# One opening stage in place of four: adjacency, diagonal, normalized x and projection together

## The chip, the cores and the metric

One Trainium2 chip, one of its cores. The metric is the device time of one execution in microseconds (us). Five engines work beside each other, each on its own queue of instructions: TensorE (PE; its weight loads are PEld), VectorE (DVE), ScalarE (ACT), GpSimd (POOL) and SyncE (SP), which here only issues transfers. They wait for one another by semaphores.

## The reference, cut to what matters

The whole program is two graph layers, each with a mixture of experts behind it. The change touches only what comes ahead of the first softmax of the first graph layer.

```python
# x: (2048, 256) float32; adj: (2048, 2048) int32, 0 or 1; W: (256, 256)
h = _layernorm(x)                                  # per row of x
Wh = h @ W.T
norms = jnp.linalg.norm(Wh, axis=1, keepdims=True)
sim = Wh @ Wh.T / (norms * norms.T + EPS)
mask = (adj > 0) | jnp.eye(N, dtype=bool)
alpha = jax.nn.softmax(jnp.where(mask, sim, -jnp.inf), axis=1)
x = x + alpha @ Wh
```

What must exist before the similarities start: the mask, turned (adjT, with ones on its diagonal); Wh and its transpose, each as a float16 high part and a float16 remainder (the low part), which are multiplied as three products; and the norms of the rows of Wh twice, as a column (norm_col, one row of Wh per partition) and as a row (norm_row, the same in every partition).

## The kernel before, in words

2048 rows are 16 tiles of 128; the constants are P = 128, T = 16, D = 256, KD = 2 halves of D, and G = 4 groups of GN = 512 rows, TG = 4 tiles each. Each helper opens a block, in which each engine has its own list of instructions; a block ends with a barrier of all engines. In the order of time:

- make_identities (lines 104 to 121): the two identity matrices and a matrix of ones.
- transpose_adjacency (336 to 402). SP loads 16 tiles of adj, 1 MB each, into three buffers (line 357), and x behind them (358). VectorE makes a float16 mask of each (371), PE turns it by 16 transposes into a PSUM tile of two banks, two of these in turns (391), and the two halves are copied out by ScalarE (400) and VectorE (365). VectorE's order is: mask of tile t, then the copy of tile t-1. Behind all tiles VectorE sets the diagonal, first 16 copies to diag (378), then 16 maxima with the identity (381). diag is read again in the second graph layer.
- normalize_and_turn (208 to 326) and split_transposed_weights (171 to 205), in one block. VectorE makes the statistics of 16 tiles (232), a chain of small steps on 128x16 (237 to 251, with ScalarE's root at 307), then for each tile the normalized float32 tile (274), PE turns it in float32 (297), ScalarE rounds it to hT_hi (323) and VectorE makes the remainder hT_lo (260). W is turned and split likewise behind it.
- project_gnn (405 to 494). Per tile PE makes Wh (matmul3, six matmuls of 256 columns), ScalarE squares it with a sum along the row (458) and rounds it (460), VectorE makes the remainder (485). Then per group and half d the transpose of Wh (six matmuls of 512 columns), squared (468), rounded (469), with its remainder (493); the squares are summed over partitions by float32 matmuls with the matrix of ones (448), which gives the row of norms. Two roots end it (473, 475).
- cosine_attention (497 to 631), not touched: it starts with a table load of ScalarE (576) and goes over 64 tiles of similarities.

POOL sets the identity matrix and nothing else in these stages. matmul3 is at line 329; its three matmuls carry lines 331 to 333 wherever it is called.

Of the kernel before, what the change touches and what calls it, by code (L numbers as in the profile page):

```python
# [98 lines left out]
def past(i, n):  # L99

    return not isinstance(i, int) or i >= n


def make_identities(nc, ident, ident16, ones):
    with ExitStack() as ctx:
        s = Scope(nc, ctx, "id_")
        cleared, done = s.sem("cleared"), s.sem("done")
        block = ctx.enter_context(nc.Block())

        @block.gpsimd  # L110
        def _(pool):
            pool.memset(ident[:, :], 0.0).then_inc(cleared, 1)
            pool.wait_ge(cleared, 1)
            pool.affine_select(out=ident[:, :], in_=ident[:, :], compare_op=ALU.not_equal, fill=1.0, base=0,
                               pattern=[[-1, P]], channel_multiplier=1).then_inc(done, 1)

        @block.vector
        def _(dve):
            dve.memset(ones[:, :], 1.0)
            dve.wait_ge(done, 1)  # L120
            dve.tensor_copy(ident16[:, :], ident[:, :])
# [214 lines left out]
def transpose_adjacency(nc, adj, ident16, adjT, diag, x, x_in):  # L336

    NB, RB = 2, 3  # L340
    with ExitStack() as ctx:
        s = Scope(nc, ctx, "adj_")
        raw = [s.sb(f"raw{i}", [P, N], I32) for i in range(RB)]
        mask = [s.sb(f"mask{i}", [P, N], F16) for i in range(NB)]
        flipped = [s.ps(f"flipped{i}", [P, T, P], F16) for i in range(NB)]
        loaded = [s.sem(f"loaded{i}") for i in range(RB)]
        masked, turned, act_out, dve_out, kept = (s.sem(n) for n in ("masked", "turned", "act_out", "dve_out", "kept"))
        x_loaded = s.sem("x_loaded")
        half = T // 2
        block = ctx.enter_context(nc.Block())  # L350

        @block.sync
        def _(sp):
            for t in range(T):
                if t >= RB:
                    sp.wait_ge(masked, t - RB + 1)
                sp.dma_start(raw[t % RB][:, :], adj[t * P:(t + 1) * P, :]).then_inc(loaded[t % RB], 16)
            sp.dma_start(x, x_in).then_inc(x_loaded, 16)
            sp.wait_ge(x_loaded, 16)

        @block.vector
        def _(dve):
            def out(t, p):
                dve.wait_ge(turned, t + 1)
                dve.tensor_copy(adjT[:, half:T, ds(t * P, P)], flipped[p][:, half:T, :]).then_inc(dve_out, 1)

            for t in range(T):
                dve.wait_ge(loaded[t % RB], 16 * (t // RB + 1))
                if t >= NB:
                    dve.wait_ge(turned, t - NB + 1)  # L370
                dve.tensor_scalar(mask[t % NB][:, :], raw[t % RB][:, :], 0, None, ALU.is_gt).then_inc(masked, 1)
                if t >= 1:
                    out(t - 1, (t - 1) % NB)
            out(T - 1, (T - 1) % NB)
            dve.wait_ge(act_out, T)
            dve.wait_ge(dve_out, T)
            each(dve, T, 4, lambda c, _:
                dve.tensor_copy(diag[:, ds(c, 1), :], adjT[:, ds(c, 1), ds(c * P, P)]).then_inc(kept, 1))
            dve.wait_ge(kept, T)
            each(dve, T, 4, lambda c, _:  # L380
                dve.tensor_tensor(adjT[:, ds(c, 1), ds(c * P, P)], diag[:, ds(c, 1), :], ident16[:, :].unsqueeze(1), ALU.max))

        @block.tensor
        def _(pe):
            def step(t, p):
                pe.wait_ge(masked, t + 1)
                if past(t, NB):
                    pe.wait_ge(act_out, t - NB + 1)
                    pe.wait_ge(dve_out, t - NB + 1)
                for c in range(T):  # L390
                    last = pe.transpose(flipped[p][:, c, :], mask[p][:, c * P:(c + 1) * P], ident16[:, :])
                last.then_inc(turned, 1)

            each(pe, T, NB, step)

        @block.scalar
        def _(act):
            def step(t, p):
                act.wait_ge(turned, t + 1)
                act.activation(adjT[:, 0:half, ds(t * P, P)], flipped[p][:, 0:half, :], ACT.Copy).then_inc(act_out, 1)  # L400

            each(act, T, NB, step)


def project_gnn(nc, hT, WT, wh_hi, wh_lo, whT_hi, whT_lo, norm_row, norm_col, ones):


    NB = 2
    with ExitStack() as ctx:
        s = Scope(nc, ctx, "wh_")  # L410
        junk = [s.sb(f"junk{i}", [P, D]) for i in range(NB)]
        squares = s.sb("squares", [P, T])
        sqT = [[s.sb(f"sqT{b}{d}", [P, GN]) for d in range(KD)] for b in range(2)]
        prod = [s.ps(f"prod{i}", [P, 512]) for i in range(NB)]
        prodT = [s.ps(f"prodT{i}", [P, GN]) for i in range(KD)]
        sums = s.ps("sums", [P, GN])
        made, sq_done, hi_done, lo_done = (s.sem(n) for n in ("made", "sq", "hi", "lo"))
        madeT, sqT_done, hiT_done, loT_done, sums_done, sums_out = (
            s.sem(n) for n in ("madeT", "sqT", "hiT", "loT", "sums", "sums_out"))
        (hT_hi, hT_lo), (WT_hi, WT_lo) = hT, WT  # L420
        block = ctx.enter_context(nc.Block())

        @block.tensor
        def _(pe):
            def tile(t, p):
                p = p % NB
                if past(t, NB):
                    pe.wait_ge(lo_done, t - NB + 1)
                for k in range(KD):
                    last = matmul3(pe, prod[p][:, 0:D], hT_hi[:, k, ds(t * P, P)], hT_lo[:, k, ds(t * P, P)],  # L430
                                   WT_hi[:, k, :], WT_lo[:, k, :], k == 0, k == KD - 1)
                last.then_inc(made, 1)

            each(pe, T, 2 * NB, tile)
            for g in range(G):
                for d in range(KD):
                    if g:
                        pe.wait_ge(loT_done, KD * (g - 1) + d + 1)
                    for k in range(KD):
                        dd, gg = slice(d * P, (d + 1) * P), slice(g * GN, (g + 1) * GN)  # L440
                        last = matmul3(pe, prodT[d][:, :], WT_hi[:, k, dd], WT_lo[:, k, dd],
                                       hT_hi[:, k, gg], hT_lo[:, k, gg], k == 0, k == KD - 1)
                    last.then_inc(madeT, 1)
                if g:
                    pe.wait_ge(sums_out, g)
                for d in range(KD):
                    pe.wait_ge(sqT_done, KD * g + d + 1)
                    last = pe.matmul(sums[:, :], lhsT=ones[:, :], rhs=sqT[g % 2][d][:, :], start=d == 0, stop=d == KD - 1)
                last.then_inc(sums_done, 1)

        @block.scalar
        def _(act):
            def tile(t, p):
                p = p % NB
                act.wait_ge(made, t + 1)
                if past(t, NB):
                    act.wait_ge(sq_done, t - NB + 1)
                act.activation(junk[p][:, :], prod[p][:, 0:D], ACT.Square, scale=UNWS,
                               accum_out=squares[:, ds(t, 1)]).then_inc(sq_done, 1)
                act.activation(wh_hi[:, ds(t, 1), 0:D], prod[p][:, 0:D].unsqueeze(1), ACT.Copy, scale=UNWS).then_inc(hi_done, 1)  # L460

            each(act, T, 2 * NB, tile)
            for g in range(G):
                for d in range(KD):
                    act.wait_ge(madeT, KD * g + d + 1)
                    if g >= 2:
                        act.wait_ge(sums_done, g - 1)
                    act.activation(sqT[g % 2][d][:, :], prodT[d][:, :], ACT.Square, scale=UNWS).then_inc(sqT_done, 1)
                    act.activation(whT_hi[:, d, g * GN:(g + 1) * GN], prodT[d][:, :], ACT.Copy, scale=UNWS).then_inc(hiT_done, 1)
                act.wait_ge(sums_done, g + 1)  # L470
                act.activation(norm_row[:, g * GN:(g + 1) * GN], sums[:, :], ACT.Copy).then_inc(sums_out, 1)
# [1833 lines left out]
```

## Time and profile before

| | us |
|---|---|
| median of 3 runs (2089.74 to 2090.21) | 2090.11 |
| the profiled execution | 2090.4 |
| its span, first to last instruction | 2088.7 |
| busy PE / DVE / ACT / POOL over the span | 1746.5 / 1377.7 / 1163.7 / 640.2 |

```profile
## 2 busy tenths in 40 slices
PE   5499974488888748868499999999999976699996
PEld 4246652267777514724146666666566654355554
DVE  5545555267777697557477777777777644688886
ACT  3386642156655452044268888888888851343332
POOL 0036640500000240032246666666666630000000
PEclk7599985599999988969789999999999977799998
DMA  9030000556666220033711120110110000000001
```

Each slice is 52 us, each digit the busy share in tenths; PEclk is the granted clock of TensorE in tenths of full speed (2.4 GHz; the other level is 1.2 GHz). The first two and a half slices are the stages that the change touches. Rows of a timeline give the start and the length in us, the engine, the line, what is written from what, how many instructions were merged, and in brackets how long the engine stood idle before and what released it.

### The profile page before, as it was taken

What the parts mean: (1) busy time and instruction counts of PE and PEld (TensorE: products, weight loads), DVE (VectorE), ACT (ScalarE), POOL (GpSimd) and SP (SyncE); (2) the same over time, 40 slices, a digit from 0 to 9 for tenths busy, and PEclk for the clock granted to TensorE, in tenths of its full rate; (3) what the DMA queues carried; (4) which work ended last, traced back from release to release, by engine and by line L of the source; (5) the groups of instructions that cost most, each with busy time, mean ns of one, the idle gap of its engine ahead of it and who ended that gap; (6) DMA issues with size and microseconds to landing.
All of it is one profiled execution on the core that took longest, in us unless ns stands there. A gap on an engine that the chain in (4) does not pass through costs nothing. (4 is left out here: it accounts for less than half of the span.)

```text
span 2088.7 us, 43741 instructions
## 1 busy us (share of the span) xinstructions
PE 1746.5 (84%) x15589; PEld 1110.4 (53%) x15589; DVE 1377.7 (66%) x2686; ACT 1163.7 (56%) x2157; POOL 640.2 (31%) x631
## 2 busy tenths in 40 slices
PE   5499974488888748868499999999999976699996
PEld 4246652267777514724146666666566654355554
DVE  5545555267777697557477777777777644688886
ACT  3386642156655452044268888888888851343332
POOL 0036640500000240032246666666666630000000
PEclk7599985599999988969789999999999977799998
DMA  9030000556666220033711120110110000000001
GB/s 362 5 116 1 1 2 8 189 170 205 208 211 210 65 66 5 7 72 80 243 43 35 53 72 14 42 43 2 42 42 2 2 1 0 1 0 0 0 0 41
DMA packets 89346, 139.08 MB, mean 67 GB/s; under 512 B 18600, under 2 KB 70896, under 8 KB 85744
## 3 DMA queue, kind: packets, MB, share of 16 engines
q1 hardware_dynamic: 83920, 116.09, 17.1%
q10 hardware_dynamic: 2208, 12.63, 2.2%
q0 software_dynamic: 3072, 8.39, 1.2%
q8 instruction: 93, 1.52, 0.3%
q14 instruction: 53, 0.43, 0.1%
HBM read 101.77 MB, written 30.98 MB: 64 GB/s over the span
## 5 line engine op out<-in xcount | busy, mean ns | idle before, releaser
L1894 POOL TENSOR_TENSOR att_p_lo<-att_prob,att_p_hi 128x512 f16<-128x512 f32 x342 | 394.5, 1155 | 269.0 <-ACT att_p_hi L1870 257.8
L1908 DVE TENSOR_REDUCE att_part<-att_probe 128x1 f32<-128x512 f32 x488 | 336.9, 691 | 173.2 <-PE att_probe L1804 173.2
L1869 ACT ACTIVATE att_prob<-att_score 128x512 f32<-128x512 f32 x342 | 204.7, 598 | 65.6 <-PE att_score L1796 26.3
L1823 PE MATMUL att_out<-a1m_v,att_p_hi 128*128 128x65 f16 x2048 | 238.6, 192 | 0.6 <-POOL att_p_lo L1894 0.6
L1825 PE MATMUL att_out<-a1m_v,att_p_lo 128*128 128x65 f16 x2048 | 238.0, 194 | 0.0
L1824 PE MATMUL att_out<-a1m_v,att_p_hi 128*128 128x64 f16 x2048 | 236.6, 191 | 0.0
L1823 PEld LDWEIGHTS att_out<-a1m_v,att_p_hi 128*128 128x128 f16 x2048 | 192.0, 97 | 61.9 <-POOL att_p_lo L1894 0.9
L1824 PEld LDWEIGHTS att_out<-a1m_v,att_p_hi 128*128 128x128 f16 x2048 | 190.0, 97 | 57.1
L1870 ACT ACTIVATE att_p_hi<-att_score 128x512 f16<-128x512 f32 x342 | 203.0, 594 | 0.0
L1794 PE MATMUL att_score<-a1m_qk 97*128 97x512 f16 x512 | 195.6, 382 | 4.6 <-DMA a1m_qk<-att_rows 4.6
L1795 PE MATMUL att_score<-a1m_qk 96*128 96x512 f16 x512 | 195.0, 381 | 0.0
L1796 PE MATMUL att_score<-a1m_qk 96*128 96x512 f16 x512 | 193.8, 379 | 0.0
L1825 PEld LDWEIGHTS att_out<-a1m_v,att_p_lo 128*128 128x128 f16 x2048 | 188.3, 96 | 0.0
L1804 PE MATMUL att_probe<-a1m_qk 96*128 96x512 f16 x488 | 185.0, 379 | 0.0
L1023 ACT ACTIVATE e_act<-e_up,e_b 128x256 f32<-128x256 f32 x184 | 75.5, 495 | 119.1 <-PE e_up L333 119.1
L1937 DVE TENSOR_TENSOR att_p_lo<-att_score,att_p_hi 128x512 f16<-128x512 f32 x170 | 115.9, 682 | 17.3 <-ACT att_score L1864 17.3
L331 PE MATMUL e_up<-m_hT_hi,m_w_hi 128*128 128x512 f16 x272 | 104.3, 384 | 19.8 <-DVE m_w_lo L2162 19.8
L2152 ACT ACTIVATE e_hid_hi<-e_mixed 128x512 f16<-128x512 f32 x68 | 42.8, 629 | 136.7 <-DVE e_mixed L2184 136.7
L331 PE MATMUL e_up<-e_hT,e_w_hi 128*128 128x256 f16 x368 | 102.0, 277 | 18.9 <-DVE e_w_lo L1048 18.5
L1863 ACT ACTIVATE att_p_hi<-att_score 128x512 f16<-128x512 f32 x170 | 101.9, 599 | 24.7 <-PE att_score L1796 5.3
L2173 DVE SCALAR_TENSOR_TENSOR l_res<-e_down,m_comb,l_res 128x256 f32<-128x256 f32 x272 | 112.3, 476 | 0.0
L332 PE MATMUL e_up<-m_hT_lo,m_w_hi 128*128 128x512 f16 x272 | 104.3, 384 | 0.0
(459 smaller groups left out, 4553.3 us busy)
## 6 DMA issues: line engine op xcount, KB each, us to landing
e_raw<-in_L_ffn_W SPq DMA_DIRECT2D x46, 1024.0 KB, 5.9
adj_raw<-in_adj SPq DMA_DIRECT2D x16, 1024.0 KB, 6.6
a1m_qk<-qk_dram ACTq DMA_DIRECT2D x12, 768.0 KB, 7.1
qk_dram<-a1h_part SPq DMA_DIRECT2D x24, 256.0 KB, 3.9
h_slots<-cos_zeros SPq DMA_DIRECT2D x23, 256.0 KB, 3.2
e_rows<-h_slots SPq DMA_DIRECT2D x23, 256.0 KB, 5.0
y_slots<-e_y SPq DMA_DIRECT2D x23, 256.0 KB, 2.2
v_dram<-l_raw SPq DMA_DIRECT2D x6, 520.0 KB, 4.9
```

Source lines behind the costliest of these rows:

```text
L331: pe.matmul(out, lhsT=a_hi, rhs=b_hi, start=first, stop=False)
L1794: pe.matmul(bank[:, :], lhsT=keys[0:QK + 1, K_HI, cc], rhs=keys[0:QK + 1, Q_HI, gg], start=True, stop=False)
L1795: pe.matmul(bank[:, :], lhsT=keys[0:QK, K_HI, cc], rhs=keys[0:QK, Q_LO, gg], start=False, stop=False)
L1796: pe.matmul(bank[:, :], lhsT=keys[0:QK, K_LO, cc], rhs=keys[0:QK, Q_HI, gg], start=False, stop=True).then_inc(scored, 1)
L1804: pe.matmul(bank[:, :], lhsT=keys[0:QK, Q_HI, t * P:(t + 1) * P], rhs=keys[0:QK, K_HI, gg], start=True, stop=True).then_inc(probed, 1)
L1823: pe.matmul(sums, lhsT=hi, rhs=v_hi_one, start=c == 0 and q == 0, stop=False, skip_group_check=True)
L1824: pe.matmul(out[b][:, q, 0:UP], lhsT=hi, rhs=v_lo, start=False, stop=False, skip_group_check=True)
L1825: last = pe.matmul(sums, lhsT=lo, rhs=v_hi_one, start=False, stop=c == T - 1, skip_group_check=True)
L1869: act.activation(prob[i % PB][:, :], bank[:, :], ACT.Exp).then_inc(prob_done, 1)
L1870: act.activation(p_hi[b][:, :], bank[:, :], ACT.Exp).then_inc(hi_done, 1)
L1894: pool.tensor_tensor(p_lo[m % NB][:, :], prob[i % PB][:, :], p_hi[m % NB][:, :], ALU.subtract).then_inc(pool_low, 1)
L1908: dve.tensor_reduce(part[r // T % 2][:, r % T // G, r % G:r % G + 1], bank[:, :], AXF, ALU.max).then_inc(reduced, 1)
```

## The change: what it does

The three helpers and make_identities (as called here) give way to one function, opening, with one block. Its parts:

- SP loads the first quarter of x, W, the other three quarters of x, then the 16 adjacency tiles into four buffers.
- VectorE makes the statistics as the quarters land, the split of W, and the chain of small steps; then per adjacency tile: the mask, what is left to do of the tile before's extras, a wait for PE's transposes of this tile, and the copy of its upper half.
- POOL normalizes x (tensor_scalar with mean and rstd as two columns), rounds it to float16 and makes the remainder, four tiles ahead and then four per group; per adjacency tile it sets the diagonal block by a copy to diag and an affine_select; per group it makes four diagonal matrices, the identity times a column of norms.
- PE turns each adjacency tile as two halves of 8 transposes, each into one of three PSUM banks. Between tiles stand the extras, by place(t): group g has the adjacency tiles 3g+1, 3g+2 and 3g+3 (third 0, 1 and 2). Third 0: the row of norms of group g-1 (four float32 matmuls of the ones with the diagonals), and the turn of two tiles of x (8 float16 transposes, of high and low parts). Third 1: the turn of the other two, and the projection of the first two. Third 2: the projection of the other two, and the two halves of the transposed Wh.
- ScalarE copies the lower halves out, the first turned pair of x, squares and rounds Wh, roots four columns of norms per group, and copies the row of norms.

The core of the diff:

```diff
-        make_identities(nc, ident, ident16, ones)
-            transpose_adjacency(nc, a["adj"], ident16, adjT, diag, x[:, :, :], tiles(a["x"]))
-                normalize_and_turn(nc, "g0n_", ident, x, D, "layer", *hT, together=both)
-                split_transposed_weights(nc, "g0w_", ident, [(a["L0_gnn_W"], WT[0][:, :, :], WT[1][:, :, :])], both)
-            project_gnn(nc, hT, WT, wh_hi, wh_lo, whT_hi, whT_lo, norm_row, norm_col, ones)
+            opening(nc, a, x, x_in, ident, ident16, ones, adjT, diag, hT, WT, wh_hi, wh_lo, whT_hi, whT_lo, norm_row, norm_col)
...
+    RB, MB, FB, SB, XC = 4, 3, 3, 4, 4
+        def place(t):
+            return divmod(t - 1, 3)
...
+        @block.tensor
+            def adjacency(t):
+                pe.wait_ge(masked, t + 1)
+                bank = 2 * t % FB
+                if t >= 2:
+                    pe.wait_ge(half1_out, t - 1)
+                for c in range(half):
+                    last = pe.transpose(flipped[bank][:, c, :], mask[t % MB][:, c * P:(c + 1) * P], ident16[:, :])
+                last.then_inc(half0_turned, 1)
+                bank = (2 * t + 1) % FB
+                if t >= 1:
+                    pe.wait_ge(half0_out, t)
...
+            def turn(pair):
+                if pair % 2:
+                    pe.wait_ge(first_out, pair // 2 + 1)
+                elif pair:
+                    pe.wait_ge(second_out, pair // 2)
+                for i in (2 * pair, 2 * pair + 1):
+                    pe.wait_ge(low, i + 1)
...
+            def project(pair):
+                pe.wait_ge(second_out if pair % 2 else first_out, pair // 2 + 1)
+                if pair:
+                    pe.wait_ge(wh_lo_done, pair)
...
+            def norms_row(g):
+                pe.wait_ge(diagonals, TG * (g + 1))
+                if g:
+                    pe.wait_ge(row_out, g)
+                for q in range(TG):
+                    last = pe.matmul(row[:, q, :], lhsT=ones[:, :], rhs=diagonal[q][:, :], start=True, stop=True)
...
+            for t in range(T):
+                adjacency(t)
+                g, third = place(t)
+                if third == 0 and 1 <= g <= G:
+                    norms_row(g - 1)
+                if third == 0 and 0 <= g < G:
+                    turn(2 * g)
+                if third == 1 and 0 <= g < G:
+                    turn(2 * g + 1)
+                    project(2 * g)
+                if third == 2 and 0 <= g < G:
+                    project(2 * g + 1)
+                    project_turned(g, 0)
+                    project_turned(g, 1)
...
+        @block.gpsimd
+            def normalized(i):
+                if i >= SB:
+                    pool.wait_ge(x_turned, (i - SB) // 2 + 1)
+                if i >= 2:
+                    pool.wait_ge(low, i - 1)
+                pool.tensor_scalar(stage[i % 2][:, :], x[:, i, :], mean[:, i:i + 1], rstd[:, i:i + 1],
+                                   ALU.subtract, ALU.mult).then_inc(staged, 1)
+                pool.wait_ge(staged, i + 1)
+                pool.tensor_copy(parts[i % SB][:, 0, :], stage[i % 2][:, :]).then_inc(high, 1)
+                pool.wait_ge(high, i + 1)
+                pool.tensor_tensor(parts[i % SB][:, 1, :], stage[i % 2][:, :], parts[i % SB][:, 0, :],
+                                   ALU.subtract).then_inc(low, 1)
...
+            for i in range(SB):
+                normalized(i)
+            for t in range(T):
+                g, third = place(t)
+                if third == 0 and 0 <= g < G - 1:
+                    normalized(TG * (g + 1))
+                    normalized(TG * (g + 1) + 1)
+                if third == 1 and 0 <= g < G - 1:
+                    normalized(TG * (g + 1) + 2)
+                    normalized(TG * (g + 1) + 3)
+                if t >= 1:
+                    diagonal_block(t - 1)
+                if third == 2 and 0 <= g < G:
+                    pool.wait_ge(norms, g + 1)
+                    if g:
+                        pool.wait_ge(row_made, g)
+                    for q in range(TG):
+                        i = TG * g + q
+                        pool.tensor_scalar(diagonal[q][:, :], ident[:, :], norm_col[:, i:i + 1], None, ALU.mult).then_inc(diagonals, 1)
...
+        @block.vector
+            for t in range(T):
+                dve.wait_ge(loaded[t % RB], 16 * (t // RB + 1))
+                if t >= MB:
+                    dve.wait_ge(half1_turned, t - MB + 1)
+                dve.tensor_scalar(mask[t % MB][:, :], raw[t % RB][:, :], 0, None, ALU.is_gt).then_inc(masked, 1)
+                g, third = place(t - 1)
+                if third == 1 and 0 <= g < G:
+                    projected(2 * g)
+                if third == 2 and 0 <= g < G:
+                    projected(2 * g + 1)
+                    projected_turned(g, 0)
+                    projected_turned(g, 1)
+                dve.wait_ge(half1_turned, t + 1)
+                dve.tensor_copy(adjT[:, half:T, t * P:(t + 1) * P], flipped[(2 * t + 1) % FB][:, :, :]).then_inc(half1_out, 1)
```

VectorE's projected and projected_turned wait for ScalarE's high parts and make the low ones from PSUM; whoever is named with d works on one half of the columns. In the third 1 VectorE also copies the second turned pair of x out, behind its copy of the adjacency tile (second_out).

## Rows read from the trace of the kernel before

**Rows 1.** Table by stage: busy us (count) PE, PEld, DVE, ACT, POOL; PEclk, DMA share, GB/s

```profile
0.00:50.00 50.00, 27.42 (x256) 23.82 (x256) 29.71 (x34) 17.67 (x17) 0.68 (x6) 0.72 0.94 375
50.00:61.00 11.00, 0.00 (x0) 0.00 (x0) 6.04 (x32) 0.00 (x1) 0.00 (x0) 0.50 0.03 11
61.00:88.00 27.00, 11.25 (x36) 5.58 (x36) 19.29 (x57) 8.24 (x19) 0.00 (x0) 0.50 0.03 10
88.00:130.00 42.00, 34.14 (x163) 16.89 (x164) 13.27 (x29) 26.28 (x71) 0.00 (x0) 0.91 0.00 1
```

**Rows 2.** Timeline of the adjacency stage: the first issue, tiles 0, 1 and 2

```profile
2.02 26.65 SPq L357 DMA_DIRECT2D adj_raw<-in_adj  x12
...
6.79 1.23 DVE L371 TENSOR_SCALAR adj_mask<-adj_raw 128x2048 f16<-128x2048 int32 x1 [5.02 <-DMA adj_raw<-in_adj]
...
8.07 1.89 PE L391 MATMUL adj_flipped<-ident,adj_mask 128*128 128x128 f16 x16 [8.07 <-DVE adj_mask L371]
9.27 1.23 DVE L371 TENSOR_SCALAR adj_mask<-adj_raw 128x2048 f16<-128x2048 int32 x1 [1.26 <-DMA adj_raw<-in_adj]
...
10.41 0.68 DVE L365 COPY adjT<-adj_flipped 128x1024 f16<-128x1024 f16 x1
...
13.27 1.05 PE L391 MATMUL adj_flipped<-ident,adj_mask 128*128 128x128 f16 x16 [0.88 <-DVE adj_mask L371]
```

**Rows 3.** Waits of SP's queue; timeline of the statistics, their chain's end, the last root

```profile
SPq L341 <- DMA x<-in_x: 11.8, 1, 11.8
...
61.03 5.33 DVE L232 BATCH_NORM_STATS2 g0n_stats<-x 128x6 f32<-128x256 f32 x16 [0.31 <-PEq L341]
...
68.20 0.25 DVE L251 RECIPROCAL g0n_rstd<-g0n_std 128x16 f32<-128x16 f32 x1 [0.34 <-ACT g0n_std L307]
...
128.43 0.20 ACT L475 ACTIVATE g_norm_col<-wh_squares 128x16 f32<-128x16 f32 x1
```

**Rows 4.** Groups of POOL by shape, whole span: busy us, mean ns of one

```profile
L596 POOL TENSOR_TENSOR cos_e_lo<-cos_em,cos_e_hi 128x512 f16<-128x512 f32 x64 | 74.1, 1158 | 5.1
L594 POOL CAST cos_e_hi<-cos_em 128x512 f16<-128x512 f32 x64 | 39.0, 610 | 176.0 <-DVE cos_em L613 176.0
...
L157 POOL TENSOR_SCALAR a1w_raw<-a1w_raw,a1w_scale 128x512 f32<-128x512 f32 x3 | 4.7, 1580 | 1.4 <-DMA a1w_scale<-in_L_ffn_w_kvnorm 1.3
...
L160 POOL TENSOR_SCALAR a1w_raw<-a1w_raw,a1w_scale 128x160 f32<-128x160 f32 x2 | 1.3, 672 | 0.0
L157 POOL TENSOR_SCALAR a1w_raw<-a1w_raw,a1w_scale 128x128 f32<-128x128 f32 x2 | 1.2, 623 | 0.0
...
L157 POOL TENSOR_SCALAR a1w_raw<-a1w_raw,a1w_scale 128x256 f32<-128x256 f32 x1 | 1.0, 1027 | 0.0
...
L1282 POOL TENSOR_SCALAR_AFFINE_SELECT g_upper<-g_upper 128x128 f16<-128x128 f16 x1 | 0.3, 283 | 0.0
```

**Rows 5.** Timeline, second layer's latents: one instruction beside POOL's, one alone

```profile
939.28 1.04 POOL L1497 TENSOR_TENSOR lat_diagonal<-ident,lat_inv 128x512 f32<-128x512 f32 x1
939.87 1.00 DVE L1523 TENSOR_TENSOR a_ckvT_lo<-lat_raw,a_ckvT_hi 128x512 f16<-128x512 f32 x1 [0.70 <-ACT a_ckvT_hi L1467]
...
954.81 0.69 DVE L1523 TENSOR_TENSOR a_cqT_lo<-lat_raw,a_cqT_hi 128x512 f16<-128x512 f32 x1 [0.69 <-ACT a_cqT_hi L1467]
```

**Rows 6.** Timeline of PE in the projection: first of twelve 512-column matmuls, what follows

```profile
108.18 0.38 PE L331 MATMUL wh_prodT<-g_hT_hi,g_WT_hi 128*128 128x512 f16 x1
...
110.77 1.98 PE L448 MATMUL wh_sums<-wh_sqT,ones 128*128 128x512 f32 x4
```

**Rows 7.** Groups of ScalarE and VectorE by shape, 0 to 330 us

```profile
L493 DVE SCALAR_TENSOR_TENSOR g_whT_lo<-wh_prodT,g_whT_hi 128x512 f16<-128x512 f32 x8 | 5.5, 692 | 10.6 <-ACT g_whT_hi L469 10.6
...
L458 ACT ACTIVATE wh_junk<-wh_prod 128x256 f32<-128x256 f32 x16 | 6.1, 384 | 9.8 <-PE wh_prod L333 9.8
...
L469 ACT ACTIVATE g_whT_hi<-wh_prodT 128x512 f16<-128x512 f32 x8 | 4.7, 591 | 0.0
...
L458 ACT ACTIVATION_READ_ACCUMULATOR wh_junk<-wh_prod x12 | 2.3, 194 | 0.0
```

More of the change, by code:

```diff
@@ L101, in past @@
     return not isinstance(i, int) or i >= n
[L104 to L121, printed above, removed]
 def split_weights(nc, prefix, items, together=None):
@@ new lines, in _ @@
+            link = Chain(dve, steps)
+            me, mo = stats[:, :, 1], stats[:, :, 4]
+            link(dve.tensor_tensor(dif[:, :], me, mo, ALU.subtract))
+            link(dve.tensor_tensor(mean[:, :], me, mo, ALU.add))
+            link(dve.tensor_scalar(mean[:, :], mean[:, :], 0.5, None, ALU.mult))
+            link(dve.tensor_tensor(second[:, :], stats[:, :, 2], stats[:, :, 5], ALU.add))
+            link(dve.tensor_tensor(dif[:, :], dif[:, :], dif[:, :], ALU.mult))
+            link(dve.tensor_scalar(second[:, :], second[:, :], 1.0 / D, LN_EPS, ALU.mult, ALU.add))
@@ L367, in _ @@
+            link(dve.scalar_tensor_tensor(var[:, :], dif[:, :], 0.25, second[:, :], ALU.mult, ALU.add))
+            dve.engine_nop().then_inc(var_done, 1)
+            dve.wait_ge(std_done, 1)
+            dve.reciprocal(rstd[:, :], std[:, :]).then_inc(rstd_done, 1)
             for t in range(T):
                 dve.wait_ge(loaded[t % RB], 16 * (t // RB + 1))
-                if t >= NB:
-                    dve.wait_ge(turned, t - NB + 1)
-                dve.tensor_scalar(mask[t % NB][:, :], raw[t % RB][:, :], 0, None, ALU.is_gt).then_inc(masked, 1)
@@ L372, in _ @@
[L372 to L402, printed above, removed]
@@ L405, in project_gnn @@
[L405 to L471, printed above, removed]
-            act.wait_ge(sums_out, G)
-            act.activation(norm_row[:, 0:N], norm_row[:, 0:N], ACT.Sqrt)
-            act.wait_ge(sq_done, T)
-            act.activation(norm_col[:, :], squares[:, :], ACT.Sqrt)
-        @block.vector
-        def _(dve):
-            dve.memset(wh_hi[:, :, D:D + 1], 1.0)
-            dve.memset(norm_row[:, N:N + GN], 1.0)
-            def tile(t, p):
-                p = p % NB
-                dve.wait_ge(hi_done, t + 1)
-                dve.scalar_tensor_tensor(wh_lo[:, ds(t, 1), :], prod[p][:, 0:D].unsqueeze(1), UNWS,
-                                         wh_hi[:, ds(t, 1), 0:D], ALU.mult, ALU.subtract).then_inc(lo_done, 1)
-            each(dve, T, 2 * NB, tile)
-            for g in range(G):
-                gg = slice(g * GN, (g + 1) * GN)
-                for d in range(KD):
-                    dve.wait_ge(hiT_done, KD * g + d + 1)
-                    dve.scalar_tensor_tensor(whT_lo[:, d, gg], prodT[d][:, :], UNWS, whT_hi[:, d, gg],
-                                             ALU.mult, ALU.subtract).then_inc(loT_done, 1)
```

177 lines of the change are left out of this document (157 added, 20 removed).

## The prediction, made before the result was known

> **What bounds the kernel now.** I read the page's slices first, then the busy table by stage, then the timeline of each stage up to the first logarithm of the similarity stage. The table [rows 1] shows four stages that follow one another, each behind a barrier: the adjacency turned (0 to 50 us), its diagonal (50 to 61), x normalized and turned (61 to 88), the projection (88 to about 128.6). POOL does nothing in all of them. In the first the DMA share is 0.94 and PE is busy 27.4 of 50 us, so loading sets it; in the second and third PE is idle or at the lower clock level (granted clock 0.50), and VectorE and ScalarE hand small tiles back and forth. The last instruction of the four is a root at 128.43 [rows 3]; the similarity stage starts with a table load right behind it. So what the change is worth is this: at which moment does that table load start? Everything later runs the same instructions in the same order. The profiled execution took 2090.4 us (span 2088.7, and 1.7 around it), 0.3 above the median of the runs.
>
> Within the first stage, look at the order of three rows [rows 2]: the mask of tile 1 is made (9.27 to 10.5) while PE still turns tile 0 (8.07 to 9.96), and only then does VectorE copy tile 0 out at 10.41. Mask and transposes overlap, so a tile costs the 2.5 us of its 1 MB load.
>
> **What goes.** The diagonal (11 us), the third stage (27 us) and the projection (40.6 us) leave the path as stages, with three barriers, the row of sums and the 2048-wide root. W's transposes and halves lie beside x's loading and cost nothing there; the last root is four-wide and within the stage. If that were all, only the 50 us of loading plus some 7 us for x would stay, and 70 us would be won. That doesn't follow, because two rings now set the pace.
>
> **The start.** x and W go through SP's queue ahead of the adjacency. The first mask before came 4.77 us after the first issue [rows 2], 2.5 of it the transfer, so about 2.3 until bytes land. SP now issues at about 0.9 instead of 2.02, there being no block for the identities. x alone came in some 6 us (SP waited 11.8 from 39.7 on [rows 3], and the last adjacency tile was there at about 45.6), so x and W land at 0.9 + 2.3 + 6.1 = 9.3. Behind the last quarter stand four statistics at 5.33/16 = 0.33 us each, then the chain of small steps, which took from 66.4 to 68.45 [rows 3], 2.1 us: 9.3 + 1.3 + 2.1 = 12.7. The first mask follows that on VectorE's queue, at 12.7 instead of 6.79. The adjacency's loads behind x need 2.5 us a tile and are never late after that.
>
> **Ring Q, VectorE and PE.** VectorE now waits for tile t's transposes, copies them out, and only then makes mask t+1; PE can't start t+1 before. The overlap of [rows 2] is gone. A tile costs mask 1.23 + transposes (1.05 at 2.4 GHz, 1.89 at 1.2 GHz) + copy 0.68 + about 0.1 of hops = 3.1 to 3.9 us. PE's extra work of a tile hides in the 2 us of copy and mask. Three tiles carry one group of 512 tokens. Their extras that don't hide: the second project waits for the low half of the first, two squares with their accumulators (0.38 + 0.19, twice, overlapped to 1.1), high half 0.59 and low half 0.69 [rows 7], of which the next transposes cover 1.05: 1.3 us; then that project (12 matmuls of 256 columns) and twelve of 512 columns: the latter took 2.59 us from 108.18 to 110.77 at 2.4 GHz [rows 6], half as wide ones are 1.3, so 3.9 at the upper level and twice that, 7.8, at the lower, less the 2 us. Ring Q is 3 x 3.1 + 1.3 + 1.9 = 12.5 us at 2.4 GHz, with a late low half some 13, and 20 at 1.2 GHz. Between them, near 16, is where the first stage's clock of 0.72 [rows 1] puts it.
>
> **Ring P, POOL.** POOL gets all normalizing. No row has its tensor_scalar with two columns on 128x256; with one column it took 1.03 us, 128x128 took 0.62 and 128x160 0.67 [rows 4]. The slope between the last two gives 0.87 for 256, the 128x512 rows gave 1.58. I take 1.0, nearest to the row of the same size, with 0.87 and 1.6 as ends. The cast of 128x512 took 0.61, so about 0.39 here; the subtraction 1.16, so about 0.67; three hops from one instruction to the next that waits for it at 0.09 (an estimate: mask to PE, 8.02 to 8.07 [rows 2], is 0.05, and POOL hops to itself). A tile of x: 2.35 us (2.2 to 2.95). A diagonal block: copy 0.29 + select 0.28 [rows 4] + two hops = 0.75. Four diagonals of 128x128: 4 x 0.61 = 2.45. For a group that is 4 x 2.35 + 3 x 0.75 + 2.45 = 14.1 us. It is a ring, since POOL's next tiles wait for x_turned, PE's turn stands behind the row of norms, and that waits for the diagonals, which POOL made last. The row's four small float32 matmuls (the 512-wide four took 1.98 [rows 6], so about 0.5) and eight transposes (half a tile's) add 1.2 to 2.4, with hops 1.9. Ring P: 16.0 us. Behind PE's wait for the diagonals stand the next turn and the next tile's transposes.
>
> **Do masks and POOL add up?** [rows 5] shows a VectorE instruction with two SBUF inputs that started while POOL was at work: 1.00 us instead of 0.69, its excess ending with POOL's instruction. No row has a mask beside POOL, so a mask costs POOL between 0 and its 1.23 us; by that row the two exclude each other. Of a group's three masks I count two, 2.5 us (0 to 3.7), since a mask that begins in one of POOL's hops or waits takes less. The Trainium skill states it harder (SBUF — State Buffer, "SBUF: two separate sides"): the port pair that VectorE's fast modes and GpSimd share is locked for a whole instruction, and the loser blocks. By it all three masks count, and the forecast below becomes about 2068.
>
> **The sum.** Ring P with masks: 16.0 + 2.5 = 18.5 us a group, longer than ring Q at any clock near 0.75. POOL starts at 12.7; eight tiles (four ahead, four in the first group) 18.8, three blocks 2.25, four diagonals 2.45, five masks at 0.83 each 4.2: the first diagonals stand at 40.4. Two more rounds: 77.4. The last group has nothing to normalize and runs by ring Q at a middle clock: row and turn 1.9, transposes 1.5, turn and project 2.8, 2.5 until the low half, project 1.9, the 512-wide twelve 3.9, transposes 1.5; then twice (copy, mask 2.0, transposes 1.5), and a last copy and block 1.6: 24.6. The stage ends at 102.0. Before, it ended at 128.6 (root at 128.43 + 0.2 [rows 3]). 26.6 us less: 2090.4 - 26.6 = 2063.8, and against the median 2063.5. I say 2064.
>
> Ends: with 0.87, no exclusion and the upper clock, the first diagonals stand at 34.5, a round is 14.8, the tail 20: the stage ends at 84 and the time is 2046. With 1.6, all masks and the lower clock: first diagonals 47, rounds of 22.6, tail 30: the end at 122, the time 2084. Both need every end at once.
>
> **Rivals.** (A) Ring P with part of the masks, as summed: 2064. (B) POOL isn't the pace: masks slip into its waits and ring Q at 13 to 16 us leads. For it: POOL's and PE's rings are within 3 us of each other. Against: 14.1 us of POOL work a group is summed from rows that it has to fill. With rounds of 15.3 and first diagonals at 37, the end is 37 + 31 + 22 = 90: 2052. (C) POOL's two-column form costs what 128x512 did, and all masks count: rounds of about 22, end 113: 2075. (D) Slower than before: POOL's normalizing is so dear that it takes more than the stages it replaces. All 16 tiles of x lie on the path (eight, four, four), so the point is 2.35 + 26.6/16 = 4.0 us a tile; a tensor_scalar of 3.1 us (three times its row) makes it 4.45 and the time 2097. Nothing shows POOL so slow: its dearest row of twice the size is 1.58. (E) The gain is given back: the similarity stage is bound by its own chain and starts from full buffers either way, so nothing suggests it, but if the tail waited as long as the four stages did, the time would be 2090.
>
> **How the numbers follow.** A 0.50, B 0.24, C 0.18, D 0.03, E 0.05. The range takes A, B and C without their outer edges, 2048 to 2078. A measurement of this kernel tells some 0.2% (4 us) from no change; A, B and C are all faster by more: 0.92 faster, 0.05 same (E), 0.03 slower (D).
>
> **What would show it.** Right: VectorE's masks 5 to 6.5 us apart instead of 2.5; POOL busy over three quarters between 13 and 78 us; PE waiting for the diagonals at tiles 4, 7 and 10; the table load near 102. Ring P wrong: POOL waits for x_turned or norms for several us a group. Exclusion wrong: masks 1.23 long and POOL's lines at their own lengths when side by side. The forecast fails by most if POOL's two-column form isn't near 1 us, since that term counts sixteen times.

## The result, and the profile after

| | before | after |
|---|---|---|
| median, us | 2090.16 | 2067.13 |
| lowest to highest, us | 2089.74 to 2090.99 | 2064.52 to 2071.78 |
| after / before, with 95% interval | | 0.9897 [0.9885, 0.9909] |
| start of the similarity stage's table load, us | 128.89 | 105.91 |

The change makes the kernel 23.0 us faster (1.1%). The profiled execution of the changed kernel took 2071.78 us, the slowest of its four; in it the opening stage ends 22.98 us earlier (128.89 - 105.91), and the stages behind it, which run the same instructions, took some 4 us longer, which the median doesn't show. So the rows of the opening stage below can be set against the median.

The table by stage answers to [rows 1]. Its stretches are the start, the way to the first diagonals, two rounds of a group, and the tail; the columns are busy us (count) of PE, PEld, DVE, ACT, POOL, then PEclk, DMA share, GB/s.

```profile
0.00:15.30 15.30, 1.09 (x4) 0.72 (x4) 8.02 (x29) 2.10 (x3) 0.68 (x6) 1.00 0.87 323
15.30:44.40 29.10, 16.03 (x132) 12.43 (x132) 13.99 (x16) 9.98 (x19) 27.25 (x34) 0.81 0.72 265
44.40:64.30 19.90, 13.16 (x108) 10.66 (x108) 8.87 (x11) 8.42 (x18) 15.53 (x22) 0.84 0.44 150
64.30:84.30 20.00, 11.99 (x108) 9.50 (x108) 8.85 (x11) 8.41 (x18) 15.88 (x23) 0.84 0.49 178
84.30:105.90 21.60, 15.34 (x148) 12.47 (x148) 11.19 (x14) 11.08 (x21) 9.16 (x18) 0.90 0.00 1
```

Read the POOL column, which was next to nothing in [rows 1]: from 15.3 to 84.3 us it is busy 58.7 of 69 us. PE is busy 60 to 66% of a round, VectorE 45%, and in the rounds the DMA share has fallen from 0.94 to below 0.5, so the loads don't set the pace. The waits from 12 to 110 us (us in total, times, longest) name who waits for POOL:

```profile
DVE adjT L601 <- PE op_flipped L393: 31.7, 8, 8.6
...
PE op_row L434 <- POOL op_diagonal L547: 18.9, 4, 6.7
...
POOL op_stage L505 <- PE op_turned L406: 6.2, 2, 3.1
```

PE stands for 5.4 to 6.7 us at each of the first three rows of norms (0.6 at the last) until the diagonals are there, and VectorE, which waits for the transposes queued behind that row, stands for 7.3 to 8.6. In return POOL waits 3.1 us twice, for x's transposes behind the row of norms: that is the ring. One round on POOL, timeline from the third group's first tensor_scalar to the second group's four diagonals, which POOL makes last in it:

```profile
47.48 1.22 POOL L505 TENSOR_SCALAR op_stage<-x,op_mean,op_rstd 128x256 f32<-128x256 f32 x1 [3.09 <-PE op_turned L406]
...
49.92 2.13 POOL L505 TENSOR_SCALAR op_stage<-x,op_mean,op_rstd 128x256 f32<-128x256 f32 x1
...
54.15 1.88 POOL L505 TENSOR_SCALAR op_stage<-x,op_mean,op_rstd 128x256 f32<-128x256 f32 x1 [0.20 <-issue]
...
60.05 1.22 POOL L520 TENSOR_SCALAR_AFFINE_SELECT adjT<-diag 128x128 f16<-128x128 f16 x1
...
61.93 2.35 POOL L547 TENSOR_SCALAR op_diagonal<-ident,g_norm_col 128x128 f32<-128x128 f32 x4
```

and VectorE's masks in the same stretch:

```profile
50.58 1.22 DVE L592 TENSOR_SCALAR op_mask<-op_raw 128x2048 f16<-128x2048 int32 x1
...
54.34 1.44 DVE L592 TENSOR_SCALAR op_mask<-op_raw 128x2048 f16<-128x2048 int32 x1
...
59.90 1.22 DVE L592 TENSOR_SCALAR op_mask<-op_raw 128x2048 f16<-128x2048 int32 x1
```

Alone, the tensor_scalar takes 1.22 us and the select 0.29. Beside a mask they take 2.13, 1.88 and 1.22: 0.91 + 0.66 + 0.93 = 2.5 us more in this round. From 47.48 to 64.28 are 16.8 us, so POOL's own work is 14.3; with the wait of 3.1 the round is 19.9.

The start, which answers to the first and third of [rows 3] (x's statistics and their chain), on VectorE and POOL:

```profile
4.34 1.41 DVE L570 BATCH_NORM_STATS2 op_stats<-x 128x6 f32<-128x256 f32 x4 [2.57 <-DMA x<-in_x]
...
8.57 0.43 DVE L570 BATCH_NORM_STATS2 op_stats<-x 128x6 f32<-128x256 f32 x1 [2.83 <-DMA x<-in_x]
...
9.51 3.68 DVE L570 BATCH_NORM_STATS2 op_stats<-x 128x6 f32<-128x256 f32 x11
...
15.02 0.25 DVE L587 RECIPROCAL op_rstd<-op_std 128x16 f32<-128x16 f32 x1 [0.34 <-ACT op_std L476]
...
15.47 1.98 POOL L505 TENSOR_SCALAR op_stage<-x,op_mean,op_rstd 128x256 f32<-128x256 f32 x1 [13.96 <-DVE op_rstd L587]
```

Behind the wait for the second quarter of x no other quarter is waited for: twelve statistics and the split of W run back to back, and only then the chain. The quarters landed one after the other. SP issued the last three at 1.81, 2.32 and 2.87 us, and from issue to landing they took (transfer view, one issue at a time):

```profile
x<-in_x SPq DMA_DIRECT2D x1, 512.0 KB, 6.7
x<-in_x SPq DMA_DIRECT2D x1, 512.0 KB, 7.7
x<-in_x SPq DMA_DIRECT2D x1, 512.0 KB, 8.6
```

So they were there at 8.5, 10.0 and 11.4 us, and the statistics of the fourth quarter, the last four of the eleven, began at about 11.85: VectorE was only 0.4 us late for it.

### The profile page after: what moved, and what is told of

The parts are those of the page before. It is cut to its first block and busy times, and to the rows that moved or that the text cites. A ratio compares the mean times of both kernels' runs of the same rounds, so it can differ in the third digit from the quotient of the medians.

```text
span 2070.0 us, 43434 instructions
## 1 busy us (share of the span) xinstructions
PE 1735.4 (84%) x15637; PEld 1112.2 (54%) x15637; DVE 1360.6 (66%) x2617; ACT 1152.6 (56%) x2130; POOL 708.0 (34%) x727
```

## The experiments

Times are medians; each interval on a ratio is about 0.17% (3.5 us) to either side, so experiments that move the stage by less are judged by their rows. Line numbers shift by a few from kernel to kernel.

**The row of norms later.** Is POOL's wait for x's transposes part of the ring, as I said?

```diff
-                if third == 0 and 1 <= g <= G:
-                    norms_row(g - 1)
                 if third == 0 and 0 <= g < G:
                     turn(2 * g)
...
                     project_turned(g, 1)
+                if third == 2 and 1 <= g <= G:
+                    norms_row(g - 1)
```

ScalarE's copy of the row moves in the same way.

> The row of norms moves from the first to the third tile of the next group, behind the 512-wide projection, on PE and on ScalarE; nothing else changes. Theory (POOL's ring is the pace, 19.9 us a round of which 3.1 are POOL's wait while PE makes the row and the turn): POOL no longer waits for PE between the diagonals and its next tile of x, so the diagonals stand 16.8 us apart instead of 19.9, the stage ends near 93 instead of 105.6 us, and the time is near 2055. Rival (the ring of VectorE and PE is close behind, at 16 us or more): the diagonals stay more than 18.5 us apart, the stage ends above 100 and the time is above 2062.

Measured: 2056.32 us, 0.9848 [0.9832, 0.9865]. The four diagonals of the first three groups start at 41.24, 58.24 and 75.23, so a round is 17.0 us instead of 20; POOL's wait for x's transposes is gone from the list, and the table load starts at 94.61. The ring of POOL and PE through the row of norms is there, and its PE part was worth 3 us a round. Of the 11.3 us by which the table load comes earlier the rounds give 5.9; the tail gives 4.6 (19.4 us from the third start instead of 24.0), and 0.8 is an earlier landing of x, which the edit doesn't touch.

**The tensor_scalar on VectorE.** Is it POOL's work that paces?

```diff
-                pool.tensor_scalar(stage[i % 2][:, :], x[:, i, :], mean[:, i:i + 1], rstd[:, i:i + 1],
-                                   ALU.subtract, ALU.mult).then_inc(staged, 1)
+                dve.tensor_scalar(stage[i % SB][:, :], x[:, i, :], mean[:, i:i + 1], rstd[:, i:i + 1],
+                                  ALU.subtract, ALU.mult).then_inc(staged, 1)
```

> VectorE makes the normalized float32 tile (four ahead, then two behind each of its copies in the first and second tile of a group, into four buffers); POOL keeps the rounding, the remainder, the diagonal blocks and the diagonals. Theory (POOL's work is the pace): POOL loses 4 x 1.29 = 5.2 us a round, so the diagonals stand about 14.8 us apart, the first ones at about 39 instead of 44.4, and the stage ends near 90: about 2051. Rival (VectorE and PE set the pace, and VectorE now gets 4 x 0.4 us a round more): rounds of 19 to 21.5 us and a time of 2066 to 2072.

Measured: 2048.35 us, 0.9798 [0.9782, 0.9815]; table load at 86.75. POOL's timeline:

```profile
37.72 2.36 POOL L543 TENSOR_SCALAR op_diagonal<-ident,g_norm_col 128x128 f32<-128x128 f32 x4 [0.75 <-ACT g_norm_col L494]
41.81 0.79 POOL L504 CAST op_parts<-op_stage 128x256 f16<-128x256 f32 x1 [1.73 <-PE op_turned L406]
...
50.94 2.34 POOL L543 TENSOR_SCALAR op_diagonal<-ident,g_norm_col 128x128 f32<-128x128 f32 x4
```

The round is 13.2 us, 6.8 less (by the theory 14.8, 5.2 less): four tensor_scalars are 4 x 1.22 = 4.9, and the wait for x's transposes also fell, from 3.09 to 1.73, as PE, which idles less, was granted the upper level throughout (PEclk 1.00 from 38 to 77 us against 0.84). VectorE took over 16 instructions and no round grew by it.

**Three more masks a group.** Do masks and POOL add up? Three more instructions of the mask's form a group, in tiles 5, 8 and 11, just ahead of the diagonals:

```diff
+                if t % 3 == 2 and 5 <= t <= 11:
+                    for n in range(3):
...
+                        dve.tensor_scalar(spare[:, :], x[:, 0:half, :].rearrange("p t d -> p (t d)"), 0, None, ALU.is_gt).then_inc(again, 1)
```

> VectorE makes three more instructions of the mask's kind (128x2048, float32 from x to float16 in a buffer that nobody reads) in tiles 5, 8 and 11, where it waits 7 to 8.6 us for PE; the output doesn't change. Theory (a mask and POOL's instructions exclude each other): VectorE's own wait hides them, but POOL loses 0.8 to 1.2 us for each, 2.5 to 3.7 us a round, so the diagonals of the second and third group stand 22.4 to 23.6 us apart and the stage ends 7 to 10 us later, at 112 to 116: about 2075. Rival (POOL's longer instructions have another cause): the same 19.9 us and 2067.

Measured: 2075.94 us, 0.9939 [0.9923, 0.9956]; table load at 113.15. The end of the second round on POOL:

```profile
61.60 1.29 POOL L519 COPY diag<-adjT 128x128 f16<-128x128 f16 x1
...
63.04 1.08 POOL L521 TENSOR_SCALAR_AFFINE_SELECT adjT<-diag 128x128 f16<-128x128 f16 x1
64.07 1.31 POOL L519 COPY diag<-adjT 128x128 f16<-128x128 f16 x1
65.52 1.12 POOL L521 TENSOR_SCALAR_AFFINE_SELECT adjT<-diag 128x128 f16<-128x128 f16 x1
66.64 2.34 POOL L548 TENSOR_SCALAR op_diagonal<-ident,g_norm_col 128x128 f32<-128x128 f32 x4
```

Small copies and selects of 0.29 us take 1.1 to 1.3, each 0.8 to 1.0 longer. By the starts of the diagonals (44.20, 66.64, 88.19) the rounds are 22.4 and 21.6; the third four hold a further 1.0 us themselves (3.34 instead of 2.35), so by their ends the rounds are 22.4 and 22.5, 2.5 longer than in the change. VectorE's masks are paid for on POOL.

**The same time in another form.** To tell this from VectorE simply being in the way, nine two-column tensor_scalars of 128x256 (3.6 us) at the same places:

```diff
+                    for n in range(9):
...
+                        dve.tensor_scalar(spare[:, :], x[:, t, :], mean[:, t:t + 1], rstd[:, t:t + 1],
+                                          ALU.subtract, ALU.mult).then_inc(again, 1)
```

> In the same three places VectorE makes nine instructions of the normalizing kind (tensor_scalar with two columns, 128x256 float32, 0.4 us each, 3.6 us in all, into a buffer that nobody reads); the output doesn't change. Theory (the exclusion belongs to the mask's fast form, not to VectorE being busy): POOL's instructions keep their lengths, the diagonals stay 19.9 us apart, 2067. Rival (any work of VectorE slows POOL): rounds of 21 to 23.5 us and a time of 2071 to 2078.

Measured: 2071.5 us, 0.9919 [0.9902, 0.9935]; a miss: by its numbers the rival came out, at its lower edge. The diagonals start at 42.58, 63.60 and 84.36, rounds of 21.0 and 20.8. VectorE's nine and the diagonals beside them:

```profile
62.16 4.17 DVE L605 TENSOR_SCALAR op_spare<-x,op_mean,op_rstd 128x256 f32<-128x256 f32 x9
...
63.60 2.87 POOL L548 TENSOR_SCALAR op_diagonal<-ident,g_norm_col 128x128 f32<-128x128 f32 x4
```

POOL's four diagonals took 2.87 instead of 2.35; VectorE's nine, each behind the one before, kept a median of 0.41 us (0.40 to 0.52). This form is not free beside POOL, but about as much time of it (9 x 0.41 = 3.7 us) cost a round 0.8 to 1.1 us where three masks (3.8 us together) cost 2.5; in the medians it is 4.4 against 8.8 us. So what VectorE runs matters, and the exclusion does not belong to the mask's form alone.

**The mask a tile ahead.** Rival B directly: VectorE makes mask t+1 before it waits for tile t's transposes, which takes the mask out of ring Q.

```diff
-            for t in range(T):
-                dve.wait_ge(loaded[t % RB], 16 * (t // RB + 1))
...
+            masks(0)
+            for t in range(T):
+                if t + 1 < T:
+                    masks(t + 1)
```

> VectorE makes the mask of tile t+1 before it waits for tile t's transposes, so that the ring of mask, transposes and copy is broken; POOL's work is as in the changed kernel. Theory (POOL's ring paces the middle): the diagonals stay 20 us apart (19.5 to 20.5), and only the tail, which has no normalizing, gets shorter by one mask in some of its tiles, 1 to 4 us: 2064.5 (2063 to 2067). Rival (the ring of VectorE and PE paces): rounds of 18 or less, the stage ends near 98, 2059 to 2061.

Measured: 2069.49 us, 0.9899 [0.9889, 0.9908], no different from the change. The diagonals start at 42.45, 62.71 and 82.70: rounds of 20.3 and 20.0. The tail, from the third start to the table load, is 21.6 us (82.70 to 104.30) against 24.0 in the change (81.9 to 105.91). Ring Q doesn't pace the middle and does pace the tail; the 2.4 us won there don't show in the median, which is above the 2063 to 2067 of the theory.

**Why POOL starts late.** First idea: the adjacency's loads, which are issued from 3.42 us on, take bandwidth from x. SP holds them until all of x has landed:

```diff
+            for c in range(XC):
+                sp.wait_ge(x_loaded[c], 16)
             for t in range(T):
```

> SP waits for all four quarters of x before it issues the first load of the adjacency; nothing else differs from the changed kernel. Theory (the late start of POOL comes from x sharing the DMA engines with the adjacency's loads): the second quarter lands before 7 us instead of 8.57, the last statistics end near 10.5, POOL's first tensor_scalar starts at 12.5 to 13.5 instead of 15.47, the rounds stay at 20 us, and the time falls by what the start gains: 2064.5 (2063 to 2066). Rival (the quarters are late for another reason, or the masks are now late for want of the adjacency): POOL starts at 15 or later, and the time is 2067 to 2071.

Measured: 2069.0 us, 0.9901 [0.9885, 0.9918]. This idea falls; the first issue of the adjacency on SP's queue, then the statistics and POOL's start:

```profile
11.48 1.99 SPq L370 DMA_DIRECT2D op_raw<-in_adj  x4
```

```profile
8.71 0.43 DVE L572 BATCH_NORM_STATS2 op_stats<-x 128x6 f32<-128x256 f32 x1 [2.81 <-DMA x<-in_x]
...
15.61 2.04 POOL L507 TENSOR_SCALAR op_stage<-x,op_mean,op_rstd 128x256 f32<-128x256 f32 x1 [14.10 <-DVE op_rstd L589]
```

With the first load of the adjacency at 11.48, the second quarter of x is waited for until 8.71 all the same. That issue waits for all of x, so x's last landing, too, is where it was, near 11.4. The table by the us, columns as above, shows what came in before it:

```profile
8.00:9.00 1.00, 0.00 (x0) 0.00 (x0) 0.29 (x1) 0.00 (x0) 0.00 (x0) 1.00 0.91 321
9.00:10.00 1.00, 0.00 (x0) 0.00 (x0) 1.00 (x4) 0.00 (x0) 0.00 (x0) 1.00 0.15 53
10.00:11.00 1.00, 0.00 (x0) 0.00 (x0) 1.00 (x5) 0.00 (x0) 0.00 (x0) 1.00 0.07 24
```

Of the 2.36 MB of x and W all but some 77 KB were in at 9.0 us; the last quarter counts as landed only with the rest. Why the rest is late wasn't tried.

Second idea: the last three quarters, issued within 1.6 us, share the DMA engines and land together. Here each waits for the quarter two before it:

```diff
             for c in range(1, XC):
+                if c >= 2:
+                    sp.wait_ge(x_loaded[c - 2], 16)
                 sp.dma_start(x[:, c * TG:(c + 1) * TG, :], x_in[:, c * TG:(c + 1) * TG, :]).then_inc(x_loaded[c], 16)
```

> SP issues the third quarter of x only when the first has landed and the fourth when the second has, so that not three quarters share the DMA engines at once; nothing else differs from the changed kernel. Theory (the last three quarters, issued within 1.6 us, land together near 8.6 to 9.5, so that twelve statistics run behind them): the second quarter lands near 5.5 to 6, its statistics run while the rest is on its way, the last statistics end near 10.5 to 11 instead of 13.19, POOL's first tensor_scalar starts at 12.7 to 13.3 instead of 15.47, rounds stay at 20, and the time falls by 2 to 3 us: 2064.5. Rival (the second quarter is late whatever is behind it, or the wait for the first landing costs as much as the sharing): POOL starts at 15 or later, 2067 to 2069.

Measured: 2069.29 us, 0.9904 [0.9888, 0.9921]. The statistics on VectorE:

```profile
7.42 0.43 DVE L572 BATCH_NORM_STATS2 op_stats<-x 128x6 f32<-128x256 f32 x1 [1.56 <-DMA x<-in_x]
8.36 2.37 DVE L572 BATCH_NORM_STATS2 op_stats<-x 128x6 f32<-128x256 f32 x7
10.90 1.41 DVE L572 BATCH_NORM_STATS2 op_stats<-x 128x6 f32<-128x256 f32 x4 [0.17 <-DMA x<-in_x]
```

The second quarter comes 1.1 us earlier, and only four statistics stand behind the last, as I had counted them. But the last lands at 10.9, so POOL starts at 14.59, 0.9 earlier, not 2 to 3, and the time doesn't tell it from the change. Nor is the 0.9 shown to be the edit's: in kernels whose start no edit touched, POOL's first tensor_scalar began anywhere between 14.68 (the later row) and 15.94 (the same time in another form), behind a last quarter that landed at 10.7 and at 11.9. What sets the start is the last landing, and the order of issue moved it little. The premise falls too: in the change the quarters land 1.4 to 1.5 us apart, not together.

**Together.** The later row and the tensor_scalar on VectorE in one kernel:

> Both earlier edits: the row of norms one third later and the tensor_scalar on VectorE. Theory: with the tensor_scalar gone, rounds are 13.2 us and set by VectorE and PE, so the 3 us that the later row gave to POOL's ring are not won a second time in the rounds (13.0, 12.7 to 13.3), but the tail keeps its 3 to 4.6 us: table load at 82 to 84, 2045 (2043 to 2047). Rival (POOL still paces): rounds fall by the 1.7 us that POOL waited for x_turned, to 11.5, table load near 78, 2040.

Measured: 2051.6 us, 0.9816 [0.98, 0.9833], not better than the tensor_scalar alone and above both expectations. The waits of POOL from 38 to 82 us say why:

```profile
POOL op_diagonal L543 <- PE op_row L434: 10.8, 3, 6.6
```

POOL writes the next group's diagonals over those that the row still has to read. With POOL early and the row late this becomes a wait of its own (rounds of 15.4, 14.0 and 13.0 by the diagonals' starts), which neither edit had alone at that size. With the mask ahead as well:

> The row later, the tensor_scalar on VectorE, and VectorE's mask made a tile ahead. Theory (the ring of mask, transposes and copy paces once POOL has been relieved): rounds fall from 13.0 to 11.5 (PE and VectorE are each busy 10 of 13 us now), tail 1 to 3 us less, table load near 77, 2039 (2037 to 2042). Rival (POOL, busy 10.2 of 13, or the masks' exclusion of POOL sets the round): rounds stay at 12.7 to 13.2, table load at 81 or later, 2043 to 2046.

Measured: 2042.06 us, 0.9766 [0.975, 0.9782], table load at 81.23, at the edge between the two expectations; POOL's wait for the row stayed (10.5 us in three), and the rounds, 16.5, 14.3 and 11.8 us by the diagonals' starts, fit neither. So the last pair leaves the row where the change has it, and takes the tensor_scalar on VectorE with the mask ahead:

> The tensor_scalar on VectorE and the mask made a tile ahead; the row of norms stays where the change has it. Theory (POOL's ring still paces the rounds: in the run with the tensor_scalar on VectorE it idles only 1.7 us a round for x's transposes): rounds stay at 12.5 to 13.2, the first diagonals come 2 to 3.5 us earlier and the tail is 2 us shorter, table load at 80 to 82, 2043 (2041 to 2045). Rival (the ring of mask, transposes and copy paces): rounds of 11.5 to 12, table load near 78, 2039.

Measured: 2041.71 us, 0.9774 [0.9758, 0.979], 25.4 us faster than the change, and as fast as the previous run with one edit less. The diagonals start at 32.83, 46.64, 59.48 and 72.13 and the table load at 79.74, 7.0 us ahead of the run with the tensor_scalar on VectorE alone: 4.9 of it before the first diagonals (0.9 of these an earlier landing of x), 2.4 in the tail (72.13 to 79.74 against 76.72 to 86.75), and nothing in the rounds. Its second round, columns as above:

```profile
35.20:49.00 13.80, 10.28 (x109) 8.08 (x108) 11.93 (x20) 8.97 (x19) 10.92 (x18) 1.00 0.67 246
```

POOL and PE are each busy 10 to 11 us of this round and of the next: no engine alone paces it any more. Issuing x in turns on top:

> As the run before it, with x's quarters issued in turns as well. Theory (the start is a term of its own that adds to the others): POOL's first work 2 to 3 us earlier, all else the same distance behind it, time 2 to 3 us below the run before it: 2040.5. Rival (an earlier start is taken up by a wait for the adjacency's first tiles, which now stand behind later quarters): within 1 us of the run before it.

Measured: 2042.45 us, 0.9782 [0.9766, 0.9798]; first diagonals at 33.16, table load at 79.55. The theory falls, and so does the rival: there was no earlier start to add or to lose. The last quarter was waited for until 11.40, and POOL's first cast began at 15.52, against 15.29 in the run before.

## Why the prediction was right, and where its steps were off

The forecast was 2064 and the median is 2067.1. By the stage's end it was 102.0 against 105.9, and the 3.9 us are the sum of four terms, one of them with the other sign:

- **The start**, 12.7, was 15.47 by POOL's first tensor_scalar: +2.8. The step that failed is the landing of x and W at 9.3: the last quarter landed at 11.4, which is 2.1 of the 2.8. Its 6.1 us for both are bytes over a rate, and short at that: by its size W adds some 0.75 us to x's 6 (an estimate, 256 KB beside 2 MB). The wait for the last bytes, which the run with the adjacency held back shows, is not in it. "Behind the last quarter stand four statistics" cost another 0.5: twelve ran without a pause behind the second quarter, so the last of them ended at 13.19, 1.8 us behind the last landing instead of 1.3. The chain, with its hop to POOL, took 2.3 instead of 2.1.
- **POOL's first eight tiles**: 27.7 us from the start to the first diagonals were 28.9, +1.2. The tensor_scalar of 1.0 was 1.22, within its ends of 0.87 and 1.6. It costs little, since the next tile's follows the subtraction without the third hop that I charged: a tile alone went from 47.48 to 49.92, 2.44 us against 2.35. Six masks fell on POOL's instructions here and cost them 5.2 us, where I had counted five for 4.2.
- **The rounds**, 18.5, were 19.9: +2.9 for two. POOL's work of 14.1 was 14.3 and the masks' 2.5 was 2.5 (2.8 in the second round). What was mis-sized is row and turn on PE, 1.9, measured 3.09. I had put the row at a quarter of the 512-wide one of [rows 6]; the trace records eight matmuls for it and 2.08 us, followed by the turn's 1.06. PE had just stood idle for over 5 us, and the granted clock from 64.3 to 67.2 is 0.50, the 1.2 GHz level; behind that it is 0.93. The last row of norms, for which PE stood only 0.6 us, took 1.16 (timeline of PE, then the table of these stretches, columns as above):

```profile
64.33 2.08 PE L434 MATMUL op_row<-op_diagonal,ones 128*128 128x128 f32 x8 [5.41 <-POOL op_diagonal L547]
66.19 1.06 PE L406 MATMUL op_turned<-ident,op_parts 128*128 128x128 f16 x8
...
98.28 1.16 PE L434 MATMUL op_row<-op_diagonal,ones 128*128 128x128 f32 x8 [0.61 <-POOL op_diagonal L547]
```

```profile
64.30:66.40 2.10, 2.07 (x10) 2.01 (x11) 0.00 (x0) 0.00 (x0) 0.00 (x0) 0.50 0.45 187
66.40:67.20 0.80, 0.80 (x11) 0.80 (x9) 0.00 (x0) 0.60 (x1) 0.00 (x0) 0.50 0.00 0
67.20:70.00 2.80, 2.79 (x36) 2.51 (x35) 1.60 (x3) 1.94 (x2) 2.48 (x4) 0.93 0.00 0
```

So 0.5 was too little for the row at either level. With PE at the upper one throughout, POOL's whole wait was 1.73 (the tensor_scalar on VectorE): the 1.9 fits that level and not the one that PE had after its wait.

- **The tail**, 24.6, was 21.6: -3.0. It ran at a granted clock of 0.90 where I had taken a middle one: the twelve 512-wide matmuls took 2.75 us (94.03 to 96.78) instead of 3.9. I didn't take the rest apart.

That the sum came within 4 us is in part luck: the tail's 3.0 made up for as much of the 6.9 that the other three lacked. Two sums of the forecast are wrong without effect on it: ring Q at the lower level adds up to 18.8, not 20 (3 x 3.9 + 1.3 + 5.8), and the slope from 128x128 to 128x160 gives 0.82 for 256 columns, not 0.87.

Of the rivals, A (POOL's ring with part of the masks) is what happened: moving the row, the tensor_scalar or masks each changed the round by what the ring gives, within 1.6 us. My sign of a wrong ring P, POOL waiting several us a group for x's transposes, came in part: 3.1 us, of which the sum held 1.9; the later row shows that this wait belongs to the ring. B falls with the mask made ahead, which left rounds of 20. C had the right direction on the form's price (1.22, not 1.6) and too large a count of masks. D and E didn't occur: a tile of x costs POOL 2.44 us, far below 4.0, and the 23 us that the stage won are in the median.

The rule of the Trainium skill (SBUF — State Buffer, "SBUF: two separate sides"), by which all three masks of a group count whole, put the time at 2068. The median lies nearer to that, but not by that rule: the rows of the round show 2.5 us of the masks' 3.7, and the difference lies in the start and in the row and the turn. [rows 5] shows less of it, too, than I read there: VectorE's instruction grew by 0.31 us in an overlap of 0.45.

## What to carry to other kernels

When stages are merged into one loop, the pace is the longest ring through the engines, not the busiest engine: add up its waits as well as its work, and price PE's share at the clock that it has after its own wait. Before work is given to an idle POOL, look at what VectorE runs beside it; here 16 tensor_scalars that cost POOL 1.22 us each went to VectorE for about 0.44 each and saved 18.8 us. And when two edits relieve the same ring, look for the buffer that the second one now waits for before adding up their gains. Price a load that an engine waits for to its last byte: here x was there at 11.4 us, not at the 9.3 of bytes over a rate.

## What the runs showed of the hardware that was not expected

- POOL's tensor_scalar pays even where it was first. The one that began at 49.92 took 2.13 us though the mask came only at 50.58, and that mask kept its 1.22. By the page of the Trainium skill named above, the instruction that starts first keeps the ports to its end and the other one waits; as far as POOL's recorded starts, which are rough, can tell, these records show the reverse for this instruction, and the measurement decides. Where POOL began 0.19 us ahead of the mask (54.15 and 54.34), both grew, by 0.66 and 0.21. It isn't so for every form: a cast that began at 28.79, 0.04 us ahead of a mask, kept its 0.40, and the mask took 1.44.
- Two-column tensor_scalars of VectorE also lengthen POOL's one-column ones, 2.35 to 2.87 for four. Which of their operands meet wasn't tried.
- Loads of 512 KB that one queue issued about 0.5 us apart landed 1.4 to 1.5 us apart: the second, third and fourth quarter of x at 8.5, 10.0 and 11.4 us. With no other loads behind them, 97% of the bytes were in at 9.0 us, and the last quarter landed near 11.4 all the same.
- A wait on POOL was paid twice: once as PE's idle time, and again as POOL's wait for a PE at the 1.2 GHz level. Where POOL was relieved, PE stayed at 2.4 GHz and POOL's wait fell from 3.09 to 1.73 us without an edit to the row or the turn.
